# Attention weights of a fused graph network made from one score product and transposed on TensorE, in place of two score products

## The diff under test

The scores are computed once, by query. The masked, negated scores that VectorE writes to SBUF anyway (`SM`) are now used, with 1/sqrt(32) moved into q; ScalarE takes the exponentials from SBUF with the row's maximum as bias and sums each row in the same instruction; VectorE or GpSimd multiplies by the inverse of the sum (VectorE's reciprocal); TensorE transposes the normalised weights, four blocks for a head (`key_transposes`); and ScalarE (17 heads) or VectorE (15) copies them from PSUM to SBUF for `weighted`. `scores_t`, `max_transposes`, `sel`, the key masks and the products with ones are gone, and the outputs of `weighted` are copied out without a factor, four of eight by ScalarE. The inverse standard deviation is a power on GpSimd, the gate is 0.5 + 0.5 tanh(z / 2), and W0 times the two halves of the GAT vector is computed from transposes of W0 on TensorE. The orders of work of all engines are changed with it: GpSimd has 19 of the 32 normalisations, one residual sum in place of four, and the low parts of three weights; VectorE has three residual sums; 18 warming products are issued in place of 19.

```diff
-            def vector_rows(k):
+            def vector_columns(k):
                 pe.wait_ge(a0_in, 16)
-                ps = take(k, "a0", wa_made, 1)
-                pe.matmul(ps[:, :], oner[0:1, :].bitcast(f32), a0r[:, :], start=True, stop=True).then_inc(a0_mm, 1)
+                ps = take(k, "a0", a0_out, 1)
+                for c in range(2 * FT):
+                    last = pe.matmul(ps[:, c:c + 1], a0r[:, c * P:(c + 1) * P], oner[0:1, 0:1].bitcast(f32), start=True, stop=True)
+                last.then_inc(a0_mm, 1)
+
+            def w0_transposes(k):
+                pe.wait_ge(w0_in, 16)
+                ps = take(k, "w0t", w0_out, 1)
+                for o in range(FT):
+                    for f in range(FT):
+                        last = pe.transpose(ps[:, o * F + f * P:o * F + (f + 1) * P], w0s[:, f, o * P:(o + 1) * P], ident[:, :])
+                last.then_inc(w0_t, 1)
+
+            def gat_vectors(k):
+
+                pe.wait_ge(a0_out, 1)
+                pe.wait_ge(w0_out, 1)
+                ps = take(k, "wa", wa_made, 1)
+                for f in range(FT):
+                    for o in range(FT):
+                        last = pe.matmul(ps[:, 2 * f:2 * f + 2], W0T[:, o, f * P:(f + 1) * P], a0c[:, :, o], start=(o == 0), stop=(o == FT - 1))
+                last.then_inc(wa_mm, 1)
...
-            def max_transposes(g, k):
-                pe.wait_ge(m_lo, g + 1)
-                ps = take(k, ("m", g), m_out, g + 1)
-                for t in range(T):
-                    last = pe.transpose(ps[:, t * P:(t + 1) * P], NMW[g % 2][:, t, :], ident[:, :])
-                last.then_inc(m_t, 1)
-
-            def scores_t(o, g, *ks):
-
-                if o == 0:
-                    pe.wait_ge(m1_made[g], 1)
-                    if g == 0:
-                        pe.wait_ge(sel_made, 2 * FT)
-                    pe.wait_ge(m_out, g + 1)
-                ps = [take(ks[r], ("st", HG * o + r, g), p_exp, NH * g + HG * o + r + 1) for r in range(HG)]
-                for r in range(HG):
-                    pe.matmul(ps[r][:, :], identb[:, :], flat(M1[g][:, :, :]), start=True, stop=False)
-                for r in range(HG):
-                    d = slice(r * DK, (r + 1) * DK)
-                    pe.matmul(ps[r][:, :], sel[d, o, :], NMT[g % 2][d, :].rearrange("p (a n) -> p a n", a=1).broadcast_to([DK, T, N]),
-                              start=False, stop=False)
-                for t in range(T):
-                    for r in range(HG):
-                        d = slice(r * DK, (r + 1) * DK)
-                        last = pe.matmul(ps[r][:, t * N:(t + 1) * N], KT[g % 2][d, o, t * P:(t + 1) * P], QT[g % 2][d, o, :],
-                                         start=False, stop=(t == T - 1))
-                last.then_inc(st_mm, 1)
-
-            def weighted(o, g, k, added=0):
+            def key_transposes(u, g, k):
+
+                pe.wait_ge(p_norm[u], g + 1)
+                ps = take(k, ("pt", u, g), p_out[u], g + 1)
+                for j in range(T):
+                    for t in range(T):
+                        last = pe.transpose(ps[:, j * N + t * P:j * N + (t + 1) * P], PQ[u][:, t, j * P:(j + 1) * P], ident[:, :])
+                last.then_inc(p_t, 1)
+
+            def weighted(o, g, k):
                 if o == 0:
                     pe.wait_ge(v_out, g + 1)
-                pe.wait_ge(p_exp, NH * g + HG * (o + 1))
-                ps = take(k, ("pv", o, g), c_out, FT * g + o + 1)
+                for r in range(HG):
+                    pe.wait_ge(p_out[HG * o + r], g + 1)
+                ps = take(k, ("pv", o, g), c_out[o], g + 1)
                 for t in range(T):
                     for r in range(HG):
-                        pe.matmul(ps[r * DK:(r + 1) * DK, 0:N], V[g][:, t, o * P + r * DK:o * P + (r + 1) * DK],
-                                  PT[HG * o + r][:, t, :], start=(t == 0), stop=(t == T - 1))
-                if added:
-                    pe.wait_ge(p_add[FT * g + o], added)
-                for t in range(T):
-                    for r in range(HG):
-                        if r >= added:
-                            last = pe.matmul(ps[r * DK:(r + 1) * DK, N:2 * N], ones[:, :], PT[HG * o + r][:, t, :],
-                                             start=(t == 0), stop=(t == T - 1))
-                        elif t == T - 1:
-                            last = pe.matmul(ps[r * DK:(r + 1) * DK, N:2 * N], ones[:, :], PA[HG * o + r][:, :], start=True, stop=True)
+                        last = pe.matmul(ps[r * DK:(r + 1) * DK, 0:N], V[g][:, t, o * P + r * DK:o * P + (r + 1) * DK],
+                                         PT[HG * o + r][:, t, :], start=(t == 0), stop=(t == T - 1))
                 last.then_inc(pv_mm, 1)
...
+            scores(0, 1, 5, 3, 1, 4); weighted(0, 0, 6); key_transposes(4, 0, 2); qk_product(0, 2, 0)
+            key_transposes(5, 0, 6); values(2, 5); key_transposes(6, 0, 2); feature_transposes2(3, 3)
+            key_transposes(7, 0, 0); qk_product(1, 2, 1); scores(1, 1, 4, 2, 6, 0); weighted(1, 0, 1)
...
-            def gat_vectors():
-                dve.wait_ge(w0_in, 16)
+            def columns_out():
                 dve.wait_ge(a0_mm, 1)
-                for j in range(2):
-                    for f in range(FT):
-                        last = dve.tensor_tensor_reduce(out=C[j][:, f, :], in0=w0s[:, f, 0:F], in1=ring["a0"][:, j * F:(j + 1) * F], scale=1.0, scalar=0.0,
-                                                        op0=ALU.mult, op1=ALU.add, accum_out=w0s[:, f, F + j:F + j + 1])
-                last.then_inc(wa_made, 1)
+                dve.tensor_copy(flat(a0c[:, :, :]), ring["a0"][:, 0:2 * FT]).then_inc(a0_out, 1)
+
+            def gat_vectors_out():
+                dve.wait_ge(wa_mm, 1)
+                dve.tensor_copy(w0s[:, :, F:F + 2], ring["wa"][:, 0:2 * FT].rearrange("p (f j) -> p f j", f=FT)).then_inc(wa_made, 1)
...
             def score_max(u, g):
-                o, r = u // HG, u % HG
-                dve.wait_ge(s_mm, FT * g + o + 1)
+                dve.wait_ge(s_mm, FT * g + u // HG + 1)
                 if u == 0:
                     dve.wait_ge(mn_made[g], 1)
+                if g:
+                    dve.wait_ge(p_exp, T * (NH * (g - 1) + u + 1))
                 for t in range(T):
                     last = dve.tensor_tensor_reduce(out=SM[u][:, t, :], in0=ring["s", u, g][:, t * N:(t + 1) * N], in1=MN[g][:, t, :], scale=-1.0,
-                                                    scalar=BIG, op0=ALU.add, op1=ALU.min, accum_out=NM[g % 2][:, t, r, o:o + 1])
+                                                    scalar=BIG, op0=ALU.add, op1=ALU.min, accum_out=NM[g % 2][:, t, u:u + 1])
                 last.then_inc(s_max, 1)
-            def max_parts(g):
-
-                dve.wait_ge(s_max, NH * (g + 1))
-                if g < 2:
-                    dve.wait_ge(z_made, 3)
-                else:
-                    dve.wait_ge(m_t, g - 1)
-                part = NMW[g % 2][:, :, :].rearrange("p t (r d) -> p t r d", d=DK)
-                dve.tensor_copy(part[:, :, :, 0:FT].bitcast(f32r), NM[g % 2][:, :, :, :]).then_inc(m_hi, 1)
-                dve.wait_ge(m_hi, g + 1)
-                dve.tensor_tensor(part[:, :, :, FT:2 * FT], NM[g % 2][:, :, :, :], part[:, :, :, 0:FT], ALU.subtract).then_inc(m_lo, 1)
-
-            def tile_sum(u, g):
-                dve.wait_ge(p_exp, NH * g + u + 1)
-                dve.tensor_tensor(PA[u][:, :], PT[u][:, 0, :], PT[u][:, 1, :], ALU.add).then_inc(p_add[FT * g + u // HG], 1)
+            def row_inverses(o, g):
+                dve.wait_ge(p_exp, T * (NH * g + HG * (o + 1)))
+                if g >= 2:
+                    for u in range(HG * o, HG * (o + 1)):
+                        dve.wait_ge(p_norm[u], g - 1)
+                dve.reciprocal(RIN[g % 2][:, :, HG * o:HG * (o + 1)], RS[g % 2][:, :, HG * o:HG * (o + 1)]).then_inc(r_inv, 1)
+
+            def row_norm(u, g):
+                dve.wait_ge(r_inv, FT * g + u // HG + 1)
+                for t in range(T):
+                    last = dve.tensor_scalar(PQ[u][:, t, :], PQ[u][:, t, :], RIN[g % 2][:, t, u:u + 1], None, ALU.mult)
+                last.then_inc(p_norm[u], 1)
+
+            def keys_out(u, g):
+                dve.wait_ge(p_t, NH * g + u + 1)
+                if g:
+                    dve.wait_ge(pv_mm, FT * (g - 1) + u // HG + 1)
+                dve.tensor_copy(flat(PT[u][:, :, :]), ring["pt", u, g][:, :]).then_inc(p_out[u], 1)
...
             def attention_out(o, g):
-                dve.wait_ge(r_inv, FT * g + o + 1)
-                if o == 0 and g >= 2:
+                dve.wait_ge(pv_mm, FT * g + o + 1)
+                if g >= 2:
                     dve.wait_ge(z_mm, upto(g - 2, None))
                     dve.wait_ge(c_t, g - 1)
-                dve.tensor_tensor(C[g % 2][:, o, :], ring["pv", o, g][:, 0:N], RI[:, o, :], ALU.mult).then_inc(c_out, 1)
-
```

(154 more changed lines are left out.)

128 lines of the change are left out of this document (48 added, 80 removed).

## What the kernel has to compute

```python
# x (32, 256, 256) float32, adj (32, 256, 256) int32 with about 3% ones and a full diagonal
def gat(h, W, a, adj):
    Wh = h @ W
    e = leaky((Wh @ a[:256])[:, :, None] + (Wh @ a[256:])[:, None, :])
    e = where(adj > 0, e, -9e15)
    return leaky(softmax(e, axis=1) @ Wh)
def attention(x, adj, Wq, Wk, Wv, Wg, bg):          # 8 heads of 32
    q, k, v = [(x @ W.T).reshape(b, n, 8, 32) for W in (Wq, Wk, Wv)]
    scores = einsum('bqhd,bkhd->bhqk', q, k) / sqrt(32)
    attn = softmax(where(adj != 0, scores, -inf), axis=-1)
    c = einsum('bhqk,bkhd->bqhd', attn, v).reshape(b, n, h)
    gate = sigmoid(concatenate([c, x], 2) @ Wg.T + bg)
    return gate * x + (1 - gate) * c
x = x + gat(maximum(layernorm(x), 0), W, a, adj)
h = maximum(layernorm(x), 0)
out = x + attention(h, adj, Wq, Wk, Wv, Wg, bg)
```

## Where the time went without the edit

| of the span of 112 us | TensorE | VectorE | ScalarE | GpSimd |
|---|---|---|---|---|
| busy, us | 103.3 | 75.1 | 63.7 | 39.0 |
| share | 92% | 67% | 57% | 35% |
| instructions | 892 | 281 | 147 | 46 |

### Its profile

The page is one execution under the profiler, slowest core; times in us unless marked ns, Lnnn a source line. Parts: engine busy times, 40 slices in busy tenths (PEclk is TensorE's granted clock), DMA queues, the critical chain, the costliest instruction groups (busy, mean ns, idle before and its releaser), DMA issues.

```text
span 112.1 us, 2494 instructions; the slowest of 8 cores (110.9 to 112.2 us)
## 1 busy us (share of the span) xinstructions
PE 103.3 (92%) x892; PEld 73.2 (65%) x892; DVE 75.1 (67%) x281; ACT 63.7 (57%) x147; POOL 39.0 (35%) x46
## 2 busy tenths in 40 slices
PE   2999999989999999999999999999999999999900
PEld 1257688468996897568657856976966575656800
DVE  2659379697999997767968331969926471446561
ACT  4112699977795273489433559452228865679070
POOL 7009542597961400428000366600007001152600
PEclk9999999999999999999999999999999999999997
DMA  3699989200000000000000000200000020000023
GB/s 78 194 286 292 230 210 314 84 0 3 6 0 0 6 0 0 0 0 0 9 0 0 0 6 0 94 6 0 0 0 6 0 94 0 6 3 0 0 94 97
DMA packets 6158, 5.93 MB, mean 53 GB/s; under 512 B 513, under 2 KB 6145, under 8 KB 6146
## 3 DMA queue, kind: packets, MB, share of 16 engines
q1 hardware_dynamic: 6146, 5.77, 17.7%
HBM read 4.72 MB, written 1.05 MB: 51 GB/s over the span
## 4 chain that ended last, share of the span: by engine, by line
PE 85%; ACT 9%; issue 2%; DVE 1%; POOL 1%; POOLq 0%; DVEq 0%
PE bank L238 8%; PE bank L144 7%; PE bank L278 7%; PE bank L145 7%; PE bank L146 7%; PE bank L258 6%; PE bank L322 6%; PE bank L266 6%; PE bank L178 5%; PE bank L194 5%; PE bank L154 4%; PE bank L261 3%; PE bank L288 3%; PE bank L332 2%; ACT E L602 2%; PE bank L169 2%
## 5 line engine op out<-in xcount | busy, mean ns | idle before, releaser
L737 POOL TENSOR_TENSOR PA<-PT 128x256 f32<-128x256 f32 x17 | 13.0, 780 | 37.4 <-ACT PT L642 37.3
L478 DVE CUSTOM_DVE_ANT_0 SM<-bank,MN 128x256 f32<-128x256 f32 x64 | 22.7, 418 | 1.8 <-PE bank L238 1.8
L642 ACT ACTIVATE PT<-bank 128x512 f32<-128x512 f32 x32 | 17.0, 598 | 11.6 <-PE bank L266 11.6
L733 POOL TENSOR_TENSOR X<-X,HR 128x512 f32<-128x512 f32 x4 | 5.9, 1484 | 14.0 <-ACT HR L616 14.0
L496 DVE TENSOR_TENSOR PA<-PT 128x256 f32<-128x256 f32 x15 | 6.7, 460 | 4.8 <-ACT PT L642 4.5
L178 PE MATMUL bank<-w0s,HT 128*128 128x258 f32 x32 | 9.2, 437 | 0.1
L238 PE MATMUL bank<-KT,QT 32*128 32x256 f32 x128 | 9.2, 400 | 0.0
L724 POOL TENSOR_SCALAR M<-ADJT 128x512 bf16<-128x512 int32 x3 | 6.0, 2003 | 8.6 <-DMA ADJT<-in_adjt 8.5
L154 PE MATMUL bank<-identb 128*128 128x512 bf16 x19 | 6.9, 510 | 2.1 <-POOL identb L693 2.1
L278 PE MATMUL bank<-PT,V 128*32 128x256 f32 x128 | 8.6, 385 | 0.0
L258 PE MATMUL bank<-M,identb 128*128 128x512 bf16 x32 | 8.2, 380 | 0.2 <-ACT PT L642 0.2
(11 more groups left out here) (119 smaller groups left out, 247.3 us busy)
## 6 DMA issues: line engine op xcount, KB each, us to landing
X<-in_x SPq DMA_DIRECT2D x4, 256.0 KB, 5.9
ADJT<-in_adjt SPq DMA_DIRECT2D x4, 256.0 KB, 8.0
ADJ<-in_adj SPq DMA_DIRECT2D x4, 256.0 KB, 8.4
out_dram<-OUT SPq DMA_DIRECT2D x3, 256.0 KB, 2.6
w0s<-in_w SPq DMA_DIRECT2D x1, 256.0 KB, 5.1
raw<-in_wq SPq DMA_DIRECT2D x1, 256.0 KB, 8.4
raw<-in_wk SPq DMA_DIRECT2D x1, 256.0 KB, 9.1
raw<-in_wv SPq DMA_DIRECT2D x1, 256.0 KB, 10.7
```

Of the source, the lines that this page charges most:

```text
L478: last = dve.tensor_tensor_reduce(out=SM[u][:, t, :], in0=ring["s", u, g][:, t * N:(t + 1) * N], in1=MN[g][:, t, :], scale=-1.0, scalar=BI ...
L642: act.activation(flat(PT[u][:, :, :]), ring["st", u, g][:, :], ACT.Exp, scale=SCALE).then_inc(p_exp, 1)
L737: pool.tensor_tensor(PA[u][:, :], PT[u][:, 0, :], PT[u][:, 1, :], ALU.add).then_inc(p_add[FT * g + u // HG], 1)
```

## Expected

TensorE bounded the stretch from 30 to 106 us, with ScalarE likely to limit the gain. 114.4 - 3 (stretch) - 0.8 (tail) - 1 (start) gave 109.6, taken as 109.0 us for earlier exponentials; range 105.0 to 114.5 us.

## Timing with the edit

Run time went up by 5.8%.

The changed kernel took 120.89 us (median of 4 runs, 120.59 to 123.68) beside 114.25 us of the kernel before in the same comparison: a ratio of 1.0577, 95% interval 1.0535 to 1.062. It is 5.8% slower. The execution of 123.68 us is of a slower kind, in which some cores show a lower granted clock than the others, and ratios and intervals leave such executions out. The profiled core has a span of 119.0 us.

A forecast was written before the change was run, and what follows sets the result against it.

The forecast's parts named there:

- middle stretch: From 30 to 106 us, 76 us long: predicted to take 73 us, 3 less, with ScalarE 94% busy.
- the start: Kernel's start: 2 us of row products go, small products and transposes come; worth perhaps 1 us.
- the tail: Kernel's end: it loses a logarithm and an exponential, about 0.8 us net.
- the price of VectorE's share: Stretch from 30 to 106 us: VectorE rises from 51.4 to about 64 us with normalisations and copies.
- The chain as a rival: Scores through copy stall TensorE, ScalarE 85% busy: stretch 80.7 us, kernel about 117 us; chance of any slower result 0.15.
- ScalarE as the limit: Stretch from 30 to 106 us: ScalarE's work rises from 42.7 to 68.6 us, 43.9 of it 64 exponentials.
- TensorE's sum: Stretch from 30 to 106 us: 20.9 and about 0.9 us removed, 14.1 us of transposes added, net 7.7 less.

## Review

### Why the prediction was wrong

The prediction said 109.0 us, 5 us faster than before; the changed kernel takes 120.89 us, 6.6 us slower than the 114.25 us beside it. The span of the slowest core grew by 6.9 us, and where they lie is seen by cutting it at the first score product and at TensorE's last product. These are that middle stretch in the kernel before, in the changed kernel, in the changed kernel with VectorE's normalisation in a form that also writes a row sum, and in the changed kernel with the normalisation left out (bounds and length in us, then busy time and instructions of TensorE, its weight loads, VectorE, ScalarE and GpSimd, then the granted clock):

```profile
32.79:106.60 73.81, 73.41 (x754) 52.37 (x753) 48.87 (x193) 40.28 (x87) 20.53 (x23) 1.00 0.03 9
36.38:114.78 78.40, 68.20 (x622) 55.89 (x621) 67.53 (x210) 52.98 (x173) 30.93 (x32) 0.98 0.04 11
35.97:104.33 68.36, 66.61 (x622) 54.07 (x621) 57.81 (x236) 53.28 (x173) 30.55 (x32) 1.00 0.04 13
36.14:102.21 66.07, 65.64 (x622) 54.13 (x621) 47.39 (x184) 52.80 (x173) 10.88 (x13) 1.00 0.04 13
```

The stretch grew by 4.6 us where the prediction had it shrink by 3; the start grew by 3.6 and the tail shrank by 1.3.

**The main cause is a wait between VectorE and GpSimd that stands in no semaphore.** The normalisation of the attention weights is split, 13 heads on VectorE and 19 on GpSimd, and one reciprocal releases both. A VectorE normalisation of 128x256 takes 0.28 us when GpSimd is idle and 1.14 us when GpSimd runs its own of 128x512, which takes 1.05 us: VectorE waits until GpSimd's instruction has ended. The 26 instructions took 20.5 us in place of about 7.3 (26 x 0.28), and they are 9% of the chain that ended last, some 11 us of it. Given a form that also writes a row sum, and so takes 0.47 us beside GpSimd or without it, the same kernel with the same orders took 110.59 us: 10.3 us less, and 3.0% less than the kernel before. That VectorE was merely given too much work is refuted by moving all 32 heads to it: 64 instructions then took 19.8 us and the kernel 116.86 us, 4.0 us faster.

**The wait in the traces and in the Trainium skill.** The Trainium skill, page "SBUF — State Buffer", section "Who interferes with whom", describes this: a `tensor_scalar` between SBUF tensors may use a second pair of ports that belongs to GpSimd too, "Whoever issues first gets the shared pair for the whole instruction", and the form that writes out its accumulator does not use it. The traces agree for the normalisations: 1.14 us beside an instruction of 1.05 us, 0.28 us alone, 469 to 481 ns in the accumulating form. They do not agree for every GpSimd instruction: in the kernel before, a VectorE `tensor_scalar` of 128x256 that started together with a GpSimd mask instruction of 1.93 us took 0.76 us, in place of 0.35 alone, and ended 1.2 us ahead of it, so the wait there was shorter than the whole instruction. The same section says that a VectorE instruction with at most one input from SBUF, outside those modes, is not touched; the masked maxima, with one input from PSUM and one from SBUF, took 0.37 to 0.43 us beside GpSimd and 0.41 to 0.42 us without it.

**The step that failed: the price of VectorE's share.** The prediction let VectorE rise from 51 to about 64 us in a stretch of 76 us "with normalisations and copies", showed no working for it, and took only ScalarE and TensorE for limits; no term stands for what GpSimd does at the same moment. In the stretch shown above VectorE rose from 48.9 to 67.5 us, 18.7 us more in place of 12.6, and about 13.2 of them (20.5 - 7.3) are the wait. The trace of the kernel before held the sign: its scaling of the GAT products on VectorE (128x256, a `tensor_scalar`) took 356 ns once and 695 ns once, both with GpSimd busy beside it. VectorE then was 61.47 us busy in the 70 us from 40 to 110 us and 27.65 in the 30 us from 80, and each wait was handed on: a reciprocal or a maximum behind a normalisation in VectorE's order came late, so ScalarE's exponentials waited 11.2 us for maxima (3.3 us with the other form of the normalisation) and TensorE was busy 59.80 of 70 us, against 57.85 of 59.6 us with the other form.

**The chain as a rival was right in direction and wrong in cause.** The prediction named a stall of TensorE behind the longer chain by head as its way to end slower, with 117 us. TensorE did stall (68.2 of 78.4 us busy), but at the wait in one step, not for the length of the chain: the chain is as long in the kernel of 110.59 us, and TensorE, 66.6 of 68.4 us busy, is hardly held up by it.

**ScalarE as the limit was wrong too.** The prediction charged each exponential 498 + 188 ns, 43.9 us for 64. The accumulator's read overlaps the next exponential, so they follow each other every 0.49 us, 31.4 us for 64. ScalarE's work in the middle stretch rose by 12.7 us, from 40.3 to 53.0, where the prediction had 25.9 more; it was busy 68% of the stretch and not 94%. ScalarE's timeline of the changed kernel:

```profile
38.71 0.50 ACT L619 ACTIVATE PQ<-SM,NM 128x256 f32<-128x256 f32 x1
39.11 0.19 ACT L619 ACTIVATION_READ_ACCUMULATOR PQ<-SM,NM 128x1 f32 x1
39.20 0.49 ACT L619 ACTIVATE PQ<-SM,NM 128x256 f32<-128x256 f32 x1
```

Two durations that overlap had been added; the distance from start to start is the price.

**TensorE's sum held as far as it could be seen.** Masks, maxima, second scores and sums went (21.8 us), 32 heads of four transposes at 0.44 us came (14.1 us), and TensorE's chain does show the transposes at 0.44 us. With the normalisation left out, the middle stretch took 66.1 us in place of 73.8: just those 7.7 us less. With VectorE's form changed and the start as before the change, the kernel took 108.60 us, 5.5 us under the kernel before; TensorE is busy 95.6 us in it, 7.7 less than before the change. These 7.7 us are the only large gain in the sum, and 1.8 us of normalisation (110.59 - 108.76 us without any) are still in the way.

**The start went the other way.** The prediction gave the change 1 us there. W0 had to be transposed, copied, multiplied and copied again, and the first product started at 11.57 us in place of 9.35; the second layer norm's transposes started at 29.36 in place of 25.38 us. Between them, ScalarE copied a weight ahead of the first column exponentials, and GpSimd ran the low parts of three weights, 512 columns each at 1.7 us, ahead of that layer norm's power; how the rest divides among these was not tried. Undone by itself, the old way to W0 times the GAT vector changed nothing measurable (120.65 us), while beside the other form of the normalisation it gave 2.0 us. A gain is only seen where nothing behind it waits longer.

**The tail was 1.3 us shorter, against 0.8.** From TensorE's last product to the end of the span it is 4.3 us (114.78 to 119.04), in place of 5.6 (106.60 to 112.16). The tanh is off the path: the chain goes from the last transposes, which end at 113.9 us, straight to VectorE's difference.

**The granted clock adds to it, by an amount that stays open.** From 52 to 55.3 us TensorE was busy only 1.69 of 3.3 us, and in the next 4.2 us the mean granted clock was 0.59, near the lower of its two levels (1.2 of 2.4 GHz). Stretches of the changed kernel:

```profile
52.00:55.30 3.30, 1.69 (x24) 0.83 (x20) 3.23 (x8) 1.13 (x3) 1.51 (x4) 1.00 0.00 0
55.30:59.50 4.20, 4.06 (x21) 4.09 (x22) 3.39 (x18) 2.61 (x10) 0.52 (x1) 0.59 0.02 4
```

The products there follow at 0.21 us in place of 0.12. With VectorE's form changed, TensorE was busy 3.17 of 3.3 us in the same stretch and the clock stayed at 1.00. So part of the 10.3 us is likely this; what idled TensorE there was the chain through two waiting normalisations and the waiting residual sum, and the clock's part was not measured apart.

### What to carry to other kernels

Before splitting element-wise work between VectorE and GpSimd, look at how long VectorE's instructions of that form take beside a GpSimd instruction, and not only at means: a minimum of 333 and a median of 1126 ns in one line was here a wait without a semaphore. If the two must run together, a form of VectorE that is slower alone can be the faster one: 0.40 us each in place of 0.28 made this kernel 10.3 us faster. Price accumulating instructions by the distance between starts, and, as here, a better start may gain nothing until the later limit is gone.

### What the runs showed of the hardware

- VectorE's `tensor_scalar` with an accumulator output (128x256, SBUF to SBUF) takes 474 ns, and its accumulator's read 82 ns overlaps the next; they follow at 0.40 us. The plain form takes 0.35 us alone, and four take 1.13 us, 0.28 each.
- GpSimd's normalisation of 128x512 took 1041 to 1045 ns in 8 of its 19 places in the changed kernel, and 1086 to 1091 ns in the 11 where a VectorE instruction that had waited ran just ahead of it: nearly all of the waiting was VectorE's. Once it was GpSimd's: beside the accumulating form one took 1490 ns while VectorE added two SBUF tensors (128x512, 0.83 us).
- A GpSimd power of two columns takes 0.72 us and the addition ahead of it 0.22 us, in place of 0.29 and 0.20 us for ScalarE's logarithm and exponential; from the addition's start to the power's end it is some 1.0 us against 0.5.
